# Five orders of stages, and a value projection that lands on both partition halves

## The diff under test

In b, d and e the value projection was one matmul with the activations stationary (128 tokens), whose result ScalarE moved to the block layout with four copies, two of which cross partition halves. It becomes four matmuls, one for each sequence and each partition half, with 64 stationary columns each; each half of the partitions then holds the values of both sequences, and ScalarE moves them with two copies of twice the width. They land in the second half of bank 1. Beside it the lists of stages are reordered: in b, d and e on TensorE and VectorE, in d on ScalarE and GpSimd too. ScalarE's `qk_natural` no longer waits for the value projection, and VectorE's `residual` now also waits for `weigh` of the same step.

```diff
--- before.py
+++ after.py
@@ -105,6 +105,7 @@
 ATTN_SIGNALS = LN_SIGNALS + ["proj", "vals", "q_out", "k_out", "v_out", "kbd", "scores", "pT_out", "pv",
                              "sums", "heads", "oT", "oT_out", "out", "resid"]
 V_OUT = 2 * SEQ
+V_HALVES = 2
 ROPE_SIGNALS = ["qk_raw", "qk_sq", "qk_ss", "qk_root", "qk_norm", "qk_inv", "qk_unit", "rope", "rope_half", "qk_rot", "qk_xpose"]
 QK_OUT = G * SEQ
 SHIFT_SIGNALS = ["max", "shifted", "pT"]
@@ -287,6 +288,10 @@
         def outs(u, T):
 
             return QK_OUT * T if u.name == "a" else T + (QK_OUT - 1) * tiles
+
+        def vouts(u, T):
+
+            return V_OUT * T if u.name == "a" else V_HALVES * T + (V_OUT - V_HALVES) * tiles
 
         def exps_of(u, T):
 
@@ -429,7 +434,7 @@
 
         def values_ps(u):
 
-            return bank[:, 7, 3 * P:4 * P] if u.name == "a" else bank[:, 1, 2 * P:3 * P]
+            return bank[:, 7, 3 * P:4 * P]
 
         def spread_keys(eng, u, s, T, k):
 
@@ -592,8 +597,8 @@
                     pipeline(pool, [(gated_hidden, L["up"]), (spread_y, L["store"])], etiles)
                     continue
                 else:
-                    stages = ([(diagonal, L["kbd"])] if name == "b" else []) + [(spread, L["kbd"]), (norm_power, L["ln"])] + \
-                             ([(shift, L["s"])] if name == "d" else [])
+                    stages = ([(diagonal, L["kbd"])] if name == "b" else []) + [(spread, L["kbd"])] + \
+                             ([(shift, L["s"])] if name == "d" else []) + [(norm_power, L["ln"])]
                 pipeline(pool, stages, tiles)
 
 
@@ -634,7 +639,6 @@
                 def qk_natural(t, k, q):
                     T = t + u.base
                     act.wait_ge(s["proj"], T + 1)
-                    act.wait_ge(s["vals"], begun(u, t + 1, "qk", "v"))
                     q_ps, k_ps = (bank[:, 1, n * P:(n + 1) * P] for n in range(2))
                     k_to = kT[:, k, :, :].rearrange("p b i -> p (b i)")
                     at_least(act, s["kbd"], T - 3)
@@ -655,6 +659,11 @@
                     act.wait_ge(s["vals"], T + 1)
                     at_least(act, s["pv"], T - 3)
                     v = v2[:, k, 0:SEQ * PVB].rearrange("p (b g h c) -> p b g h c", b=SEQ, g=PAIRS, h=2)
+                    if u.name != "a":
+                        v_ps = bank[:, 1, 2 * P:4 * P].rearrange("p (b g h c) -> p b g h c", b=SEQ, g=PAIRS, h=2)
+                        for hh in range(2):
+                            act.copy(half_rows(v, hh)[:, :, :, hh, 0:DH], half_rows(v_ps, hh)[:, :, :, hh, :]).then_inc(s["v_out"], 1)
+                        return
                     v_ps = values_ps(u).rearrange("p (g h c) -> p g h c", h=2, c=DH)
 
                     for hh in range(2):
@@ -762,8 +771,8 @@
                 if name == "a":
                     stages = [(raw_out, L["raw"]), (x_out, L["f1"]), (qk_out, L["qk"]), (v_out, L["v"]), (exps, L["s"]), (o_out, L["o"])]
                 elif name == "d":
-                    stages = [(exps_T(0), L["pt"]), (qk_natural, L["qk"]), (v_out, L["v"]), (pos_rows, L["pos"]), (x_out, L["f1"]),
-                              (exps_T(1), L["pt"]), (o_out, L["o"])]
+                    stages = [(exps_T(0), L["pt"]), (qk_natural, L["qk"]), (exps_T(1), L["pt"]), (pos_rows, L["pos"]), (v_out, L["v"]),
+                              (x_out, L["f1"]), (o_out, L["o"])]
                 else:
                     stages = [(exps_T(0), L["pt"]), (qk_natural, L["qk"]), (v_out, L["v"]), (x_out, L["f1"]), (exps_T(1), L["pt"]),
                               (o_out, L["o"])]
@@ -1011,6 +1020,8 @@
                 def residual(t, k, q):
                     T = t + u.base
                     dve.wait_ge(s["out"], T + 1)
+                    if u.name in "bde":
+                        dve.wait_ge(s["pv"], begun(u, t + 1, "resid", "pv"))
                     dve.tensor_tensor(tile_of(t), tile_of(t), out_ps, ALU.add).then_inc(s["resid"], 1)
 
                 def mix(t, k, q):
@@ -1057,7 +1068,7 @@
                         dve.tensor_tensor(posbd[:, :, :], kT[:, 0, 0, :].unsqueeze(2).broadcast_to([P, S, HR]),
                                           headmask_sb[:, HG:].unsqueeze(1).broadcast_to([P, S, HR]), ALU.mult).then_inc(s["pos_set"], 1)
                     shifts = [(add_positions, L["s"]), (row_max, L["s"])] if name == "d" else [(softmax_shift, L["s"])]
-                    stages = shifts + [(residual, L["resid"]), (heads, L["pv"])] + norm
+                    stages = shifts + norm + [(residual, L["resid"]), (heads, L["pv"])]
                 pipeline(dve, stages, tiles)
 
 
@@ -1134,7 +1145,7 @@
 
                     at_least(pe, s["q_out"], outs(u, T))
                     at_least(pe, s["k_out"], outs(u, T))
-                    at_least(pe, s["v_out"], V_OUT * begun(u, t, "qk", "v"))
+                    at_least(pe, s["v_out"], vouts(u, begun(u, t, "qk", "v")))
                     if u.name == "d":
                         at_least(pe, s["qv"], t)
                     if u.cross:
@@ -1146,7 +1157,7 @@
 
                 def values(t, k, q):
                     T = t + u.base
-                    at_least(pe, s["v_out"], V_OUT * T)
+                    at_least(pe, s["v_out"], vouts(u, T))
                     if u.name == "a":
                         pe.wait_ge(s["xT"], T + 1)
                     else:
@@ -1154,7 +1165,16 @@
                         at_least(pe, s["k_out"], outs(u, begun(u, t, "v", "qk")))
                         if u.name == "d":
                             at_least(pe, s["qv"], begun(u, t, "v", "qk") - u.base)
-                    pe.matmul(values_ps(u), ctx_sb[:, k, :] if u.cross else xT[:, k, :], w(u.name + "_v"), start=True, stop=True).then_inc(s["vals"], 1)
+                    if u.name == "a":
+                        pe.matmul(values_ps(u), xT[:, k, :], w("a_v"), start=True, stop=True).then_inc(s["vals"], 1)
+                        return
+                    if u.cross:
+                        pe.wait_ge(ctx_sem[u.name][k], 16 * q + 16)
+                    for b in range(SEQ):
+                        for hh in range(2):
+                            mm = pe.matmul(half_rows(bank, hh)[:, 1, (2 + b) * P:(3 + b) * P],
+                                           (ctx_sb if u.cross else xT)[:, k, b * S:(b + 1) * S], w(u.name + "_v"), start=True, stop=True)
+                    mm.then_inc(s["vals"], 1)
 
                 def rope_xpose(t, k, q):
                     T = t + u.base
@@ -1231,7 +1251,7 @@
                 def weigh(t, k, q):
                     T = t + u.base
                     pe.wait_ge(s["pT_out"], exps_of(u, T + 1))
-                    pe.wait_ge(s["v_out"], V_OUT * T + V_OUT)
+                    pe.wait_ge(s["v_out"], vouts(u, T + 1))
                     at_least(pe, s["heads"], T)
                     if u.name in "bde":
                         at_least(pe, s["resid"], begun(u, t, "pv", "out"))
@@ -1298,12 +1318,12 @@
                     pe.wait_ge(bias_set, BIAS_SET)
                     pe.matmul(bank[:, 7, 0:S], w("d_p"), pos_e_sb[:, :], start=True, stop=True).then_inc(s["pos_set"], 1)
                     pe.wait_ge(s["pos_set"], 3)
-                    pipeline(pe, [(scores, L["s"]), (prob_xpose(0), L["pt"]), (project, L["qk"]), (values, L["v"]), (weigh, L["pv"]),
-                                  (pos_scores, L["pos"]), (project_out, L["out"]), (xpose, L["f1"]), (prob_xpose(1), L["pt"]),
-                                  (o_xpose, L["o"])], tiles)
+                    pipeline(pe, [(scores, L["s"]), (values, L["v"]), (prob_xpose(0), L["pt"]), (project, L["qk"]), (xpose, L["f1"]),
+                                  (prob_xpose(1), L["pt"]), (pos_scores, L["pos"]), (o_xpose, L["o"]), (project_out, L["out"]),
+                                  (weigh, L["pv"])], tiles)
                 else:
-                    pipeline(pe, [(scores, L["s"]), (prob_xpose(0), L["pt"]), (project, L["qk"]), (values, L["v"]), (weigh, L["pv"]),
-                                  (project_out, L["out"]), (xpose, L["f1"]), (prob_xpose(1), L["pt"]), (o_xpose, L["o"])], tiles)
+                    pipeline(pe, [(scores, L["s"]), (values, L["v"]), (prob_xpose(0), L["pt"]), (project, L["qk"]), (xpose, L["f1"]),
+                                  (prob_xpose(1), L["pt"]), (o_xpose, L["o"]), (project_out, L["out"]), (weigh, L["pv"])], tiles)
 
 
 def constants(tiles):
```

## The computation

```python
def reference(x, ctx, ...):                    # x: (B, 64, 128) per sequence, 16 heads of 8
    x = x + rope_attention(layernorm(x))       # stage a
    x = x + masked_cross_attention(layernorm(x), ctx, mask)   # stage b
    x = x + relu2_gated_ffn(layernorm(x))      # stage c
    # stage d: self attention with a relative position term
    q, k, val = heads(x @ Wq + bq), heads(x @ Wk + bk), heads(x @ Wv + bv)
    score = (einsum("bhsp,bhtp->bhst", q + u, k) + relative_shift(einsum("bhsp,htp->bhst", q + v, pos))) / sqrt(8)
    out = einsum("bhst,bhtp->bhsp", softmax(score), val) @ Wo + bo
    x = x + out
    x = x + cross_attention(layernorm(x), ctx) # stage e, with biases
    x = x + top2_of_8_experts(layernorm(x))    # stage m, 512 hidden
    return x
```

## Baseline

| what | value |
| --- | --- |
| time, median of 3 runs | 2486.4 us (2484.51 to 2492.71) |
| profiled execution, its own time / its span | 2478.52 / 2476.3 us |
| busy share of the span: TensorE, VectorE, ScalarE, GpSimd | 77%, 58%, 51%, 59% |
| mean granted TensorE clock | 0.862 |
| stretch inside b (560 to 620 us): TensorE, VectorE, ScalarE busy | 60.00, 48.59, 36.28 us at clock 1.00 |
| stretch inside e (1560 to 1620 us): TensorE, VectorE, ScalarE busy | 60.00, 52.78, 43.47 us at clock 1.00 |
| inside d (1000 to 1300 us, about 29 tiles): longest waits | GpSimd for `moments` (L926) 189.7 us; VectorE for `project_out` (L1261) 155.5 us; TensorE for `shift` (L532) 76.3 us |

### Its profile

How to read it: one execution, slowest core, us unless ns; L and a number is a source line. 1 busy time by engine, 2 the same in 40 slices (tenths; PEclk the granted TensorE clock), 3 DMA queues, 4 the chain that set the end, 5 groups by cost and what they waited for, 6 DMA issues and landing times. The chain is left out here.

```text
span 2476.3 us, 62906 instructions
## 1 busy us (share of the span) xinstructions
PE 1906.5 (77%) x20877; PEld 1460.3 (59%) x20877; DVE 1433.5 (58%) x3863; ACT 1251.1 (51%) x4126; POOL 1448.8 (59%) x2056
## 2 busy tenths in 40 slices
PE   4888888999976667777777789999800089999991
PEld 3777776888865445555555567777500057666671
DVE  3666665888879654444444568887720035444446
ACT  4777775666658554444444557776511134443440
POOL 7999995454557443333333434343658867777771
PEclk9999999999989797667677889999555589999996
DMA  9300000000000243333333400001001111111117
GB/s 319 73 2 2 2 2 10 17 16 17 16 5 2 86 132 108 103 103 111 103 112 103 130 23 18 19 17 43 1 32 51 51 40 44 44 44 43 44 41 212
DMA packets 114550, 145.15 MB, mean 59 GB/s; under 512 B 14337, under 2 KB 90690, under 8 KB 113474
## 3 DMA queue, kind: packets, MB, share of 16 engines
q1 hardware_dynamic: 105794, 123.56, 16.9%
q0 software_dynamic: 8448, 17.58, 2.1%
HBM read 76.55 MB, written 64.54 MB: 57 GB/s over the span
## 5 line engine op out<-in xcount | busy, mean ns | idle before, releaser
L508 POOL TENSOR_TENSOR veps<-mv,eps 128x1 f32<-128x1 f32 x384 | 73.4, 191 | 682.3 <-DVE mv L926 677.0
L692 ACT ACTIVATE arena<-bank 128x512 f32<-128x512 f32 x384 | 229.6, 598 | 365.2 <-PE bank L1227 364.4
L1227 PE MATMUL bank<-w_sb,arena 128*128 128x128 f32 x1536 | 258.3, 295 | 148.3 <-POOL arena L532 145.6
L1241 PE MATMUL bank<-v,arena 128*64 128x64 f32 x8192 | 334.2, 242 | 1.7 <-ACT arena L692 1.7
L1241 PEld LDWEIGHTS bank<-v,arena 128*64 128x64 f32 x8192 | 296.4, 154 | 40.8 <-issue 21.0
L1227 PEld LDWEIGHTS bank<-w_sb,arena 128*128 128x128 f32 x1536 | 187.2, 150 | 203.9 <-POOL arena L532 174.7
L538 POOL TENSOR_TENSOR root<-ss,half 128x20 f32<-128x20 f32 x64 | 262.4, 4100 | 0.0
L1014 DVE TENSOR_TENSOR x_sb<-x_sb,bank 128x128 f32<-128x128 f32 x256 | 73.2, 286 | 320.4 <-PE bank L1261 297.0
L1081 PE MATMUL bank<-w_sb,xn 128*128 x544 | 257.7, 596 | 0.0
L662 ACT COPY v<-bank 64x64 f32<-64x64 f32 x1024 | 216.1, 211 | 20.0
L579 POOL TENSOR_TENSOR arena<-arena 128x512 f32<-128x512 f32 x136 | 171.1, 1258 | 89.8 <-ACT arena L740 88.8
(11 more groups left out here) (177 smaller groups left out, 4618.7 us busy)
## 6 DMA issues: line engine op xcount, KB each, us to landing
pos_dram<-arena SPq DMA_DIRECT2D x64, 512.0 KB, 2.6
arena<-pos_dram SPq DMA_DIRECT2D x128, 256.0 KB, 3.8
sorted_rows<-arena SPq DMA_DIRECT2D x4, 2244.0 KB, 27.6
arena<-sorted_rows SPq DMA_DIRECT2D x136, 66.0 KB, 1.8
ctx_sb<-in_ctx_in SPq DMA_DIRECT2D x128, 64.0 KB, 1.9
arena<-y_tok SPq DMA_DIRECT2D x32, 256.0 KB, 4.1
w_sb<-in_w SPq DMA_DIRECT2D x3, 2048.0 KB, 13.6
out<-x_sb SPq DMA_DIRECT2D x16, 256.0 KB, 3.4
```

The costliest lines, as they stand in the source:

```text
L692: act.activation(pT[:, k % 2, half * HALF:(half + 1) * HALF], bank[:, 7, :], ACT.Exp, scale=SCALE).then_inc(s["pT_out"], 1)
L1227: mm = pe.transpose(bank[:, 7, g % (PAIRS // 2) * P:(g % (PAIRS // 2) + 1) * P], probs[:, k % 2, g * P:(g + 1) * P], ident)
L1241: mm = pe.matmul(half_rows(pv_ps, b)[:, g * PVW:g * PVW + PVN], pT[:, k % 2, g * P + b * S:g * P + (b + 1) * S], v2[:, k, b * PVB + g * PV ...
```

## Expected

The prediction took TensorE at full clock to bound e, and likewise b, with a wait-bound loop in d. It summed 2486 + 140 - 40 to about 2585 us and predicted 2580 us, between 2455 and 2660.

## Measured

The edit cost 2.1% of the run time.

The changed kernel took 2540.41 us, median of 4 runs (2539.14 to 2543.71), against 2488.77 us (2484.51 to 2492.71) before: ratio 1.021, 95% interval 1.0188 to 1.0232, so 2.1% slower. The profiled execution took 2543.71 us.

The account below looks back on a forecast made before the run.

Parts of the forecast that it names:

- o_xpose behind x_out opens a gap: b and e: o_xpose waits for x_out, 2.6 us after the first transposes; e's step 5.3 to 5.8 us, was 4.3.
- The three added matmuls: TensorE in e: the new value projection adds 0.2 us a step if the halves overlap, 0.6 us if not.
- Two ScalarE copies fewer: ScalarE in e: the change takes 0.45 of 0.91 us of copies from an engine that has slack there.
- Over 128 tiles plus 140 us: b and e together: steps longer by about 1 us or more add 140 us to the kernel.
- a loop of 10.29 us: d: the loop through residual, norm, norm_power and shift, which the change cuts.
- another of about 7.5 us: d: new loop, o_xpose behind exps, qk_natural, second exps, pos_rows, values and x_out; about 7.5 us at full clock.
- The old loop: d before the change: the loop taken as about 8 us at clock 0.94 and 10.3 at 0.70.
- the mixed clock: d: TensorE still pauses some 2 us each step, so the clock stays mixed in part; d gives back some 40 us.
- its way to faster: Clock high throughout d gives back 150 to 200 us, b and e lose only 80: 2410 us; chance of faster 0.22.

## Afterwards

### Why the prediction was right in direction and where it was off

**The main cause of the slowdown is the new order in b and e.** With the old orders put back in these two sublayers alone, the changed kernel took 2417.7 us and not 2540.4 (the kernel before took 2494.6 beside that run and 2488.8 beside the changed one). A step went from 4.59 to 5.80 us in b and from 4.25 to 5.49 in e, and the kernel lost 74 us by b and 73 by e.

- *b and e have TensorE as their bound at full clock, and o_xpose behind x_out opens a gap.* Right, and shown: TensorE, without idle time before, was busy 51.3 of 60 us in e. With nothing changed but x_out moved ahead of the projections' and values' copies on ScalarE, the kernel took 2456.9 us and the steps were 4.67 us in e and 5.15 in b. So the wait for x_out is 0.82 us of the 1.24 us that a step of e got longer, and 0.65 of 1.21 in b. The prediction put o_xpose 2.6 us after the first transposes; the trace has 1654.95 to 1657.58, 2.63 us. The gap before the matmul shows only 0.56 us of the 0.82, but TensorE's weight loads stood still for 0.77 us.
- *The three added matmuls cost 0.2 or 0.6 us a step.* The lower figure was right: under the old orders the new projection made a step 0.21 us longer in b and 0.22 in e. The four matmuls issue within 0.58 us (1654.37 to 1654.95) where the one took 0.32 us (1559.73 to 1560.05); four at the one's pace of 0.22 us each would be 0.88 us. So the two column halves overlap: in the next step the first two, one for each half of the partitions, start 6 ns apart (1659.851 and 1659.857) and last 0.32 us each. The Trainium skill, "TensorEngine Tiling (Array Packing)", section "When to Use Tiling", gives 64 stationary columns as the case for twofold column tiling; the trace agrees.
- *The rest*, 0.20 us in e and 0.35 in b. The second transposes now stand close behind the first and wait 0.22 us for the first exps; with x_out moved this gap was still there, and with the old orders TensorE shows no wait. It has the size of the rest in e, but no run takes it away alone, and some 0.13 us in b stays open. The prediction did not have it as a term of its own.
- *Two ScalarE copies fewer save nothing in b and e under the old orders, since ScalarE had slack.* Right: with the new projection alone ScalarE's busy time in 60 us of e went from 43.5 to 37.3 us, and the step went up by the matmuls. Under the new orders the copies do lie in the chain, but the one matmul in place of four gives about the same back: with the orders alone the steps were 5.64 us in b and 5.53 in e.
- *Over 128 tiles plus 140 us.* Measured 147.
- *In d a loop of 10.29 us is cut and another of about 7.5 us takes its place.* The new loop was right: 7.51 us from one o_xpose to the next at full clock (1206.23 to 1213.74), with TensorE idle for 1.97 us until x_out, behind pos_rows, was done; this is read from the trace, no run moved x_out in d. The old loop was taken as about 8 us at clock 0.94; steps of 7.68 and 9.17 us in turn, 8.4 on average, are what the trace has there.
- *In d the mixed clock stays in part, so d gives back some 40 us.* This is the term that was mis-sized, and the prediction gave no sum for it. d gave back 88 us (568.0 to 480.2), and from 1000 to 1300 us the granted clock went from 0.69 to 0.93. Had that been seen, the sum would have been about 2540 us and not 2585.

**What d gained is mostly clock** (its clocks are means from 1000 to 1300 us). Before, in nearly every step of the middle of d the clock fell to the lower of its two levels during the wait for shift (2.5 us), and TensorE resumed at 1.2 GHz: 10.24 us a step where the few steps at full clock throughout took 7.68. With the old kernel and one useless matmul more in d, the clock of d was 0.89, d took 512.7 us and the kernel 2425.1 against 2485.3. With the new projection and all the old orders the clock was 0.89, d took 515.4 us and the kernel 2451.7. With the new orders alone these were 0.84, 511.1 and 2560.7. So either half of the change by itself breaks the pattern in which nearly every step ran slow and is worth 53 to 57 us in d; both together reach 88. The share of the shorter loop itself is small: 7.50 us against 7.68 at full clock, an estimate of about 12 us over 64 steps. (Against the new projection under the old orders, where a step at full clock took 7.89 us, the orders are worth 0.39 us a step, about 25 us.) The Trainium skill, "TensorE: Matmul & The Clock Gate", section "HAM oscillation — how this bites in real kernels", tells of a loop that waits in each iteration and starts each one throttled; in the kernel before the trace agrees, with the clock at 0.50 for 6.8 us in 26 of the 30 steps from 1000 to 1300 us.

**What stays open:** why one more matmul lifts the clock that far. In the kernel before, the falls came as far apart as the steps (1206.2, 1216.4 and 1226.7 us, with steps of 10.24), each in the wait. With one useless matmul the clock fell 20 times in 34 steps, and with three of them 26 times in 31 (clock 0.85, most steps 9.9 us, 2475.1 us in all), each time for half as long. So it is not the amount of work alone; how the fall lies against the step seems to matter, and no run isolates that. The prediction named as its way to faster a clock that stays high all through d, worth 150 to 200 us, and overlapping matmuls with a loss of only 80 us in b and e. The matmuls overlapped, but the clock still fell in d (0.93), d gave back 88 us, and b and e lost 147, because of the wait for x_out.

### What to carry to other kernels

When a list of stages is reordered, write down for each wait the place of its partner in the other engine's list: a long stage (weigh, 1.15 us) stood between the two ends of a handshake and hid it, and with it moved to the end the handshake cost 0.8 us a step in e and 0.65 in b until the partner was moved as well. Judge each sublayer by itself: this change held a gain of 3% (2417.7 us with the orders of b and e left alone) under a loss of 2%. And where the clock of a stretch is at the lower level in nearly every step, a change of a few tenths of a microsecond a step can move the stretch by some 50 us (one useless matmul took 55 us off d, two more put 47 back), so such a term deserves a wide range, or a run.

### What the runs showed of the hardware that was not expected

- One redundant matmul a step (about 0.2 us of work in each of 64 steps) took the kernel from 2485.3 to 2425.1 us, with the granted clock of d up from 0.69 to 0.89; a step at full clock even got longer by it, 7.90 us and not 7.68. Three of them gave only 2475.1 us.
- The clock does not only fall in a wait. In the kernel before it fell in the idle stretch and was low for about 6.8 us (1216.4 to 1223.3); with the redundant matmul it fell after TensorE had resumed, and was low for about 3.4 us (1159.0 to 1162.4), in some steps and not in others.
- With norm moved ahead of residual in d, the 128x128 normalize on VectorE took 1.95 us and not 0.33 in all 58 steps where it started 0.03 to 0.04 us behind shift on GpSimd (1.90 us, from 1204.49; normalize from 1204.53), and ended within 0.1 us of it. In the one step where it started 0.16 us ahead of shift it took 0.34 us. It cost nothing here, as VectorE still waited 1.50 us for weigh behind it. The Trainium skill, "SBUF — State Buffer", section "SBUF: two separate sides", calls the port pair of these two engines an exclusive lock that blocks the loser for a whole instruction; the trace agrees.
